# A flamingo-like block on eight cores: first attention with values that carry a column of ones, and its division moved behind the sums

## The chip, the cores and the metric

The program runs on the 8 cores of one Trainium2 chip. Each core holds 16 of the 128 sequences, 64 tokens each, so 1,024 tokens in 8 tiles of 128 tokens; no core talks to another. The metric is the device time of the slowest core in microseconds. Within a core the engines work side by side and meet by semaphores: TensorE (PE, and PEld for its weight loads), VectorE (DVE), ScalarE (ACT), GpSimd (POOL) and SyncE (SP), which issues most of the transfers.

## The reference, cut to what matters

```
x = x + tanh(g_xattn[0]) * attention(layernorm(x), ctx, ctx)      # 16 heads of 8, D = 128
x = x + tanh(g_ffn[0])   * experts(layernorm(x))                  # 32 experts of 64, top 8, and a shared one
x = x + tanh(g_xattn[1]) * attention(layernorm(x), ctx)           # 16 heads of 64
x = x + tanh(g_ffn[1])   * experts(layernorm(x))                  # 8 experts of 512, top 2

# the first attention, for each sequence b and head h
qp, kp, vp = q @ Wq.T + bq, k @ Wk.T + bk, v @ Wv.T + bv
scores = qh @ kh.T / sqrt(8)                                      # 64 x 64
out    = softmax(scores) @ vh                                     # 64 x 8
```

Everything is float32. There is no output projection in the first attention: its heads' outputs stand side by side in the 128 columns of a token.

## The kernel before

The program is four blocks, one after the other: attention_0, experts_0, attention_1 and experts_1. A block ends when all its engines have come to their ends; only then does the next begin. The change touches attention_0 and the first VectorE instructions of experts_0.

attention_0 works in N = 4 pairs of token tiles (i = 0 to 3, tiles 2i + t with t = 0, 1). A tile holds two sequences (b = 0, 1), rows 0 to 63 and 64 to 127. For one pair:

- VectorE normalizes (z, L114), TensorE turns z (turn_z, L693) into the bank `early`, and ScalarE copies it (zT, L597).
- TensorE projects keys and queries (project_qk, L703 and L700). ScalarE spreads the keys over four head groups (kz, L606) and makes four masked copies of the queries (qm, L612).
- TensorE makes the scores of 16 heads in four matmuls a tile (L717), into one of two double banks (`scores[:, t]`).
- VectorE takes each row's maximum (L522) and subtracts it (L526). ScalarE takes the exponential (L626). VectorE adds up 16 denominators and takes reciprocals (L532, L534). GpSimd multiplies the probabilities by them (L463).
- TensorE turns the probabilities, eight 128x128 transposes (turn, L727), and ScalarE copies them out in two halves (probsT, L619).
- TensorE projects the values (project_v, L708); VectorE adds the bias and lays them into `vz`, zeros beside them, so that one weight tile of 32 columns holds two heads of both sequences (L517).
- weigh_values (L741): eight matmuls a tile, 32-column weight tiles from vz against 128 columns of probsT, which give transposed heads in `late[:, 0:256]`. ScalarE copies them (keep_heads, L632). `output` (L751): eight matmuls with these as weights and a constant of zeros and ones (`place`) moving, which puts each head into its columns of the token rows, in `late[:, 256:512]`.
- VectorE's update (L539) adds gate times that to x and takes the new statistics (L61).

The order of each engine is written out by hand. The weighting lags by a pair: in pass i TensorE turns and weighs the probabilities of pair i - 1. TensorE's order in pass i is: scores (i, 0), weigh (i-2, 1), turn (i-1, 0), turn z of i + 1, output (i-2, 1), scores (i, 1), projections of i + 1, weigh (i-1, 0), turn (i-1, 1), output (i-1, 0), values of i.

Two other jobs run in these passes. ScalarE rounds chunks of the experts' weights to their high part (weights_high, L637), GpSimd subtracts to get the low part (weights_low, L468), for five chunks, and splits four chunks of the second attention's weights (L480, L482). SyncE loads the later chunks when earlier ones have been split. And the first router (class Front0) wants x of tiles 0 to 3: variance and root of it (L67 to L104), z (L114), turned (L145), logits (L162), the Sigmoid (L225), then on VectorE the choice of groups and experts (L182 to L256). For it the last pass and the end of the block have an order of their own. The last pair's update stands at the beginning of experts_0 (L981); the experts' first sum into `late` waits for it (attended_added).

## Time and profile before

| | us |
|---|---|
| median of 3 runs | 389.28 (388.32 to 462.31) |
| profiled execution | 388.21 |
| its span, slowest core (core 3) | 386.3 |
| spans of the eight cores | 378.8 to 386.3 |
| first attention's block, to the experts' first matmul | 86.8 |

| engine | busy us of the span | share |
|---|---|---|
| TensorE matmuls | 327.3 | 85% |
| TensorE weight loads | 262.5 | 68% |
| VectorE | 285.5 | 74% |
| ScalarE | 214.5 | 56% |
| GpSimd | 141.7 | 37% |

Busy shares are means over four blocks with different limits. What counts for this change is read in the first 87 us, where no engine is busy throughout, by which instruction waits for which. A matmul in float32 leaves two records, each with a weight load; a transpose leaves one. Matmul ends are modelled and overlap the next start.

### The profile page before, as it was taken

The page shows a single profiled execution, that of the slowest core. Times are in us where ns is not written, and L with a number is a line of the kernel's source. Part 1 is how long each engine was busy: PE and PEld are TensorE (multiplying, and loading weights), DVE is VectorE, ACT ScalarE, POOL GpSimd, SP SyncE. Part 2 cuts the span into 40 slices and gives each one's busy share as a digit, 9 for nine tenths or more (in the row PEclk, how much of TensorE's full clock was granted, in tenths as well). Part 3 has the DMA queues.
Part 4 walks back from the last instruction along what each step waited for, and adds up shares of the span by engine and source line. Part 5 has one row for each costly group of instructions (what it writes and reads, how often), then busy time and mean ns, then how long its engine had stood idle before and what let it go on. Part 6 is the DMA issues. An engine that isn't in the chain of part 4 may idle for free. (4 is left out here: it accounts for less than half of the span.)

```text
span 386.3 us, 7104 instructions; the slowest of 8 cores (378.8 to 386.3 us)
## 1 busy us (share of the span) xinstructions
PE 327.3 (85%) x2682; PEld 262.5 (68%) x2682; DVE 285.5 (74%) x569; ACT 214.5 (56%) x364; POOL 141.7 (37%) x107
## 2 busy tenths in 40 slices
PE   0658987649999999999996998949599899999994
PEld 0447765437786777687774977837488677888883
DVE  2587768887958758744898758898728869777776
ACT  1676775624574543554570653713647667877770
POOL 3477874541544654542093466852200000000000
PEclk9978989588999999999996998968879989999998
DMA  4830412000000000001103012200007000420000
GB/s 121 221 136 7 127 61 68 2 1 3 0 0 3 0 1 2 0 1 61 50 7 105 2 58 67 78 24 0 2 3 218 2 0 1 162 59 28 2 0 27
DMA packets 7569, 16.50 MB, mean 43 GB/s; under 512 B 2016, under 2 KB 2656, under 8 KB 7536
## 3 DMA queue, kind: packets, MB, share of 16 engines
q1 hardware_dynamic: 5952, 11.80, 10.3%
q0 software_dynamic: 1152, 4.19, 3.4%
q8 instruction: 21, 0.34, 0.4%
q10 hardware_dynamic: 432, 0.07, 0.1%
q14 instruction: 12, 0.10, 0.1%
HBM read 15.50 MB, written 0.56 MB: 42 GB/s over the span
## 5 line engine op out<-in xcount | busy, mean ns | idle before, releaser
L915 POOL TENSOR_TENSOR e_hidden_lo<-e_hidden,e_hidden_hi 128x512 fp32r<-128x512 f32 x32 | 41.6, 1301 | 52.7 <-ACT e_hidden_hi L928 52.4
L1548 ACT ACTIVATE e_active<-e_up,b_sb 128x512 f32<-128x512 f32 x64 | 44.1, 693 | 21.3 <-PE e_up L1513 19.3
L1579 DVE TENSOR_TENSOR e_hidden_lo<-e_active,e_hidden_hi 128x512 fp32r<-128x512 f32 x64 | 43.7, 691 | 16.3 <-ACT e_hidden_hi L1539 14.7
L993 DVE TENSOR_TENSOR e_raised<-e_up,e_gated 128x512 f32<-128x512 f32 (+1 forms) x34 | 23.4, 689 | 22.0 <-PE e_up L843 16.6
L938 ACT ACTIVATE e_gated<-e_gate 128x512 f32<-128x512 f32 (+1 forms) x34 | 20.2, 595 | 24.6 <-PE e_gate L843 24.5
L928 ACT ACTIVATE e_hidden_hi<-e_hidden 128x512 fp32r<-128x512 f32 x34 | 21.3, 629 | 19.4 <-DVE e_hidden L975 19.2
L1539 ACT ACTIVATE e_hidden_hi<-e_active 128x512 fp32r<-128x512 f32 x48 | 30.1, 626 | 0.0
L1110 POOL TENSOR_TENSOR a_probs<-a_probs,a_rden 128x512 f32<-128x512 f32 x16 | 16.4, 1048 | 32.0 <-DVE a_rden L1164 32.0
L1511 PE MATMUL e_up<-zT_hi,w_hi 128*128 128x512 f32 x64 | 25.9, 405 | 0.3 <-PEq L1060 0.3
L1512 PE MATMUL e_up<-zT_lo,w_hi 128*128 128x512 f32 x64 | 25.8, 403 | 0.0
L1513 PE MATMUL e_up<-zT_hi,w_lo 128*128 128x512 f32 x64 | 25.7, 402 | 0.0
L717 PE MATMUL a_scores<-a_kz,a_qm 128*128 128x256 f32 x64 | 20.5, 477 | 3.2 <-ACT a_qm L612 3.2
L1261 ACT ACTIVATE a_probs<-a_probs 128x1024 f32<-128x1024 f32 x8 | 8.5, 1061 | 24.0 <-DVE a_probs L1157 24.0
L975 DVE TENSOR_TENSOR e_hidden<-e_spread,e_raised 128x512 f32<-128x512 f32 x32 | 21.8, 680 | 0.0
L463 POOL TENSOR_TENSOR a_probs<-a_probs,a_rden 128x1024 f32<-128x1024 f32 x8 | 15.2, 1902 | 17.2 <-DVE a_rden L534 17.2
L1141 DVE COPY a_values<-a_work 128x512 f32<-128x512 f32 x16 | 10.7, 681 | 11.4 <-PE a_work L1311 11.3
L717 PEld LDWEIGHTS a_scores<-a_kz,a_qm 128*128 128x128 f32 x64 | 14.6, 239 | 6.4 <-ACT a_qm L612 3.9
L841 PE MATMUL e_gate<-zT_hi,w_hi 128*128 128x512 f32 (+1 forms) x34 | 14.4, 422 | 4.6 <-PEq L376 4.6
L1126 POOL TENSOR_TENSOR w_lo<-a_staging,w_hi 128x1024 fp32r<-128x1024 f32 x6 | 14.2, 2371 | 8.4 <-issue 8.4
L468 POOL TENSOR_TENSOR w_lo<-a_staging,w_hi 128x1280 fp32r<-128x1280 f32 x5 | 14.6, 2935 | 0.0
L1331 PEld LDWEIGHTS a_scores<-a_keys,fa_q 64*64 64x64 f32 x512 | 11.6, 182 | 4.3 <-issue 4.3
L1511 PEld LDWEIGHTS e_up<-zT_hi,w_hi 128*128 128x128 f32 x64 | 12.1, 190 | 3.6 <-issue 0.6
(259 smaller groups left out, 993.3 us busy)
## 6 DMA issues: line engine op xcount, KB each, us to landing
a_staging<-in_w_moe POOLq DMA_DIRECT2D x8, 512.0 KB, 3.9
e_spread<-f_rows SPq DMA_DIRECT2D x16, 256.0 KB, 6.5
a_staging<-in_w_moe SPq DMA_DIRECT2D x5, 640.0 KB, 6.6
fa_q<-in_w_attn SPq DMA_DIRECT2D x4, 512.0 KB, 7.3
out<-x_sb SPq DMA_DIRECT2D x2, 256.0 KB, 2.0
x_sb<-in_x SPq DMA_DIRECT2D x1, 384.0 KB, 8.2
ctxT_sb<-in_ctxT SPq DMA_DIRECT2D x1, 384.0 KB, 8.2
a_v_in<-in_v_in SPq DMA_DIRECT2D x1, 320.0 KB, 8.8
```

The lines of the kernel that those rows point to most:

```text
L717: last = pe.matmul(scores[:, t, half, :, b, :], q, kz[:, 2 * t + b, :, :], start=True, stop=True)
L915: pool.tensor_tensor(hidden_lo[:, g % RING, :], hidden[:, g % RING, :], hidden_hi[:, g % RING, :].bitcast(F32), ALU.subtract).then_inc(hid ...
L928: act.activation(hidden_hi[:, g % RING, :], hidden[:, g % RING, :], ACT.Copy, bias=0.0).then_inc(hidden_hi_ready, 1)
L938: act.activation(gated[0:m, g % 2, :], gate[0:m, g % 2, :], ACT.Silu, bias=0.0).then_inc(gated_ready, 1)
L975: dve.tensor_tensor(hidden[:, g % RING, :], spread[:, j % 2, :], raised[:, g % 2, :], ALU.mult).then_inc(hidden_ready, 1)
L993: dve.tensor_tensor(raised[0:m, g % 2, :], up[0:m, g % 2, :], gated[0:m, g % 2, :], ALU.mult).then_inc(raised_ready, 1)
L1511: pe.matmul(up[:, q % 4, :], w_hi, z_hi, start=True, stop=False)
L1512: pe.matmul(up[:, q % 4, :], w_hi, z_lo, start=False, stop=False)
L1513: pe.matmul(up[:, q % 4, :], w_lo, z_hi, start=False, stop=True).then_inc(up_mm, 1)
L1539: act.activation(hidden_hi[:, g % RING, :], active[:, g % 4, :], ACT.Copy, bias=0.0).then_inc(hi_ready, 1)
L1548: act.activation(active[:, q % 4, :], up[:, q % 4, :], ACT.Gelu, bias=s.b1[:, q:q + 1]).then_inc(active_ready, 1)
L1579: dve.tensor_tensor(lo, active[:, g % 4, :], hi.bitcast(F32), ALU.subtract).then_inc(lo_ready, 1)
```

## The change

- Values: project_v now keeps the natural order of columns, and VectorE writes value plus bias for both sequences in one instruction, into `values_and_one`, nine columns a head, of which the ninth is 1 (set once by GpSimd). `place`, the reordering of Wv and the zeroed vz are gone.
- weigh_values: for each head and sequence one matmul, probabilities (64 keys x 64 queries) as weights, nine columns of values and ones moving: 32 a tile, 64 records. The result stands in token rows in `late`, with the sum of the unnormalized probabilities in the ninth column. Denominators, normalize on GpSimd, keep_heads and output are gone.
- update: VectorE takes the reciprocal of the 32 sums of a pair, multiplies, and adds gate times the mean to x, now from SBUF. The same three stand at the start of experts_0 for the last pair.
- The order of TensorE, VectorE and ScalarE is new: probabilities are turned in the pass of their own scores, and the weighting lags by half a pair. `front`, the router's bank, is `early` instead of scores.

```diff
+    def add(self, dve, k):
+        dve.reciprocal(self.over[:, :, :, :], self.sums[:, :, :, 8:9])
+        dve.drain()
+        return dve.tensor_tensor(self.mean[:, :, :, :], self.sums[:, :, :, 0:8],
+                                 self.over[:, :, :, :].broadcast_to([P, 2, HEADS, 8]), ALU.mult)
+
+    def into_x(self, dve, k):
+        xt = self.s.x[:, 2 * k:2 * k + 2, :]
+        dve.drain()
+        dve.scalar_tensor_tensor(out=xt, in0=self.mean[:, :, :, :].rearrange("p t h d -> p t (h d)"),
+                                 scalar=self.s.gates[:, 0:1], in1=xt, op0=ALU.mult, op1=ALU.add)
...
         @block.gpsimd
...
             for i in range(N):
-                normalize(i)
                 weights_low(i)
                 if i < N - 1:
                     attention_parts(i + 1)
             weights_low(N)
...
         @block.vector
             def values(k):
                 dve.wait_ge(v_mm, k + 1)
...
+                v = early[:, 0:2 * P].rearrange("p (t h d) -> p t h d", t=2, d=8)
+                bias = bv[:, :].rearrange("p (h d) -> p h d", d=8).unsqueeze(1).broadcast_to([P, 2, HEADS, 8])
+                dve.tensor_tensor(values_and_one[:, k % 2, :, :, 0:8], v, bias, ALU.add).then_inc(v_ready, 1)
...
             def update(k):
                 dve.wait_ge(y_mm, 2 * k + 2)
...
+                s.weighted.add(dve, k).then_inc(y_read, 1)
+                s.weighted.into_x(dve, k)
                 dve.drain()
                 s.ln.statistics(dve, 2 * k, 2)
...
             for i in range(N):
                 if i > 0:
-                    denominators(i - 1, 1)
-                if i == 1:
+                    values(i)
+                softmax_top(i, 0)
+                softmax_shift(i, 0)
+                if i == N - 1:
+                    f0.low_part(dve, 0, front)
+                softmax_top(i, 1)
+                softmax_shift(i, 1)
+                if i == 0:
                     dve.wait_ge(loaded_too, 16 * len(then))
...
+                    values(0)
+                if i > 0 and i < N - 1:
+                    update(i - 1)
+                if i == N - 2:
                     s.ln.variance(dve, 0, 4)
...
                     s.ln.scale(dve, 0, 4)
                     f0.normalize(dve, 0)
                 if i + 2 < N:
                     normalize_pair(i + 2)
...
             f0.score_groups(dve, 0)
             f0.count_before(dve)
+            update(N - 2)
             f0.mask_scores(dve)
             f0.take_top8(dve)
             f0.over_their_sum(dve)
...
         @block.scalar
...
             for i in range(N):
...
                 if i + 1 < N:
                     normalized_transposed(i + 1)
...
+                if i == N - 1:
+                    f0.high_part(act, 0, front)
                 exponential(i, 0)
                 if i + 1 < N:
+                    queries(i + 1)
+                keep_turned(i, 0)
+                if i == N - 1:
+                    f0.score(act, 0, front)
+                exponential(i, 1)
+                if i + 1 < N:
                     keys(i + 1)
...
+                keep_turned(i, 1)
+                weights_high(i)
             weights_high(N)
...
         @block.tensor
             def turn_z(k):
                 pe.wait_ge(z_ready, k + 1)
-                if k > 1:
-                    pe.wait_ge(v_ready, k - 1)
+                if k > 0:
+                    pe.wait_ge(v_ready, k)
...
             def project_v(k):
+                pe.wait_ge(q_ready, k + 1)
+                pe.wait_ge(k_ready, k + 1)
...
             def weigh_values(i, t):
...
                 if t == 0:
                     pe.wait_ge(v_ready, i + 1)
                     if i > 0:
-                        pe.wait_ge(x_new, i)
+                        pe.wait_ge(y_read, i)
+                pe.wait_ge(pT_ready, 4 * i + 2 * t + 2)
                 for half in range(2):
...
+                    for g in range(4):
+                        for r in range(2):
+                            head, at = 4 * g + 2 * half + r, (4 * half + g) * P + r * S
+                            for b in range(2):
+                                rows = slice(S * b, S * b + S)
+                                last = pe.matmul(late[rows, 9 * (HEADS * t + head):9 * (HEADS * t + head) + 9],
+                                                 probsT[rows, t, at:at + S], values_and_one[rows, i % 2, t, head, :],
+                                                 start=True, stop=True)
                 last.then_inc(y_mm, 1)
...
             for i in range(N):
+                if i > 0:
+                    project_v(i)
                 score(i, 0)
...
+                if 0 < i < N - 1:
                     turn_z(i + 1)
...
+                if i == N - 1:
+                    pe.wait_ge(v_ready, N)
+                    f0.turn_z(pe, 0, front)
                 score(i, 1)
                 if i == 0:
                     pe.wait_ge(loaded_too, 16 * len(then))
+                    project_v(0)
+                    turn_z(1)
                 if i + 1 < N:
                     project_qk(i + 1)
                 if i > 0:
...
+                    weigh_values(i - 1, 1)
+                turn(i, 0)
+                if i == N - 1:
+                    pe.wait_ge(rest_loaded, 16 * len(rest))
+                    f0.logits(pe, 0, front)
+                weigh_values(i, 0)
+                turn(i, 1)
             weigh_values(N - 1, 1)
...
 # experts_0, VectorE
             f0.split_weights(dve, 0, f0.masked[:, :, :])
...
+            s.weighted.add(dve, PAIRS - 1).then_inc(attended_added, 1)
+            s.weighted.into_x(dve, PAIRS - 1)
             dve.drain()
             s.ln.statistics(dve, NT - 2, 2)
```

## Rows read from the trace of the kernel before

**Rows 1.** The head of the page.
```profile
span 386.3 us, 7104 instructions; the slowest of 8 cores (378.8 to 386.3 us)
```

**Rows 2.** Table by stretches: busy us and instructions per engine, clock, DMA.
```profile
66.00:88.00 22.00, 11.67 (x95) 9.16 (x96) 18.71 (x51) 10.04 (x15) 9.68 (x4) 0.73 0.00 1
88.00:176.00 88.00, 85.62 (x381) 65.91 (x381) 63.01 (x148) 46.53 (x81) 41.65 (x32) 0.99 0.00 1
```

**Rows 3.** The timeline (start us, us, operation): first row maximum of each pass.
```profile
18.45 1.23 DVE L522 TENSOR_REDUCE a_top<-a_scores 128x16 f32<-128x1024 f32 x1 [0.85 <-PE a_scores L717]
...
30.54 1.23 DVE L522 TENSOR_REDUCE a_top<-a_scores 128x16 f32<-128x1024 f32 x1 [1.49 <-PE a_scores L717]
...
42.47 1.23 DVE L522 TENSOR_REDUCE a_top<-a_scores 128x16 f32<-128x1024 f32 x1
...
55.57 1.23 DVE L522 TENSOR_REDUCE a_top<-a_scores 128x16 f32<-128x1024 f32 x1 [0.83 <-PE a_scores L717]
```

**Rows 4.** The timeline, the tail of first attention and the first expert matmul.
```profile
75.27 5.92 POOL L468 TENSOR_TENSOR w_lo<-a_staging,w_hi 128x1280 fp32r<-128x1280 f32 x2
75.37 3.07 DVE L182 TENSOR_TENSOR larger<-f_groups 128x256 f32<-128x256 f32 x1
...
81.55 0.43 DVE L189 TENSOR_TENSOR equal<-equal,tri_sb 128x256 f32<-128x256 f32 x1
...
86.13 0.29 DVE L256 TENSOR_TENSOR f_masked<-f_masked,f_total 128x128 f32<-128x128 f32 x1 [0.38 <-issue]
...
86.79 0.77 PE L841 MATMUL e_gate<-zT_hi,w_hi 128*128 128x512 f32 x1 [4.62 <-PEq L376]
```

**Rows 5.** Groups of instructions by line, 0 to 88 us.
```profile
L534 DVE RECIPROCAL a_rden<-a_den 128x16 f32<-128x16 f32 x8 | 2.0, 253 | 0.6
...
L626 ACT ACTIVATE a_probs<-a_below_top 128x1024 f32<-128x1024 f32 x8 | 8.5, 1063 | 3.8 <-DVE a_below_top L526 3.8
...
L612 ACT ACTIVATE a_qm<-a_early,a_bq_masked,a_qk_in 128x256 f32<-128x256 f32 x16 | 7.8, 566 | 0.1
...
L619 ACT ACTIVATE a_probsT<-a_turned 128x512 f32<-128x512 f32 x16 | 8.9, 602 | 1.5 <-PE a_turned L727 1.5
...
L606 ACT ACTIVATE a_kz<-a_early,a_qk_in 32x256 f32<-32x256 f32 x12 | 5.6, 466 | 1.5 <-PE a_early L700 1.4
...
L637 ACT ACTIVATE w_hi<-a_staging 128x1280 fp32r<-128x1280 f32 x5 | 6.3, 1277 | 0.0
```

**Rows 6.** The timeline, bursts of TensorE within the passes.
```profile
34.30 0.59 PE L700 MATMUL a_early<-a_zT,a_qk_in 128*128 128x256 f32 x2
...
35.40 1.09 PE L727 MATMUL a_turned<-ident_sb,a_probs 128*128 128x128 f32 x8
...
39.26 0.71 PE L708 MATMUL a_early<-a_v_in,ctxT_sb 128*128 128x128 f32 x4 [1.00 <-ACT a_qm L612]
...
39.80 1.89 PE L717 MATMUL a_scores<-a_kz,a_qm 128*128 128x256 f32 x8
```

**Rows 7.** TensorE's timeline: bursts with small weight tiles or few columns.
```profile
43.44 0.97 PE L751 MATMUL late<-a_v_in,a_heads 128*64 128x64 f32 x16
...
224.29 1.16 PE L1353 MATMUL a_scores<-a_pT,a_values 64*64 64x64 f32 x64
...
268.16 0.96 PE L162 MATMUL a_work<-f_router,zT 128*128 128x8 f32 x8
```

**Rows 8.** The timeline, VectorE's root and normalizations for the router.
```profile
65.31 0.16 DVE L92 TENSOR_SCALAR ln_rstd<-ln_var 128x4 int32<-128x4 int32 x1
...
67.94 1.11 DVE L114 TENSOR_SCALAR z<-x_sb,ln_mean,ln_rstd 128x128 f32<-128x128 f32 x4
```

**Rows 9.** The timeline, ScalarE: the table load ahead of the Sigmoid.
```profile
71.17 1.28 ACT L225 ACT_TABLE_LOAD   x1
```

**Rows 10.** The timeline, TensorE's first work after the idle time in the tail.
```profile
69.11 0.92 PE L145 MATMUL a_scores<-ident_sb,z 128*128 128x128 f32 x4 [3.89 <-DVE z L114]
...
72.03 1.89 PE L162 MATMUL a_scores<-f_router,zT 128*128 128x32 f32 x8 [2.00 <-DVE zT_lo L155]
```

More of the change, by code:

```diff
@@ L368, in keep_q, with __init__ @@
         act.activation(self.q[:, 2 * c:2 * c + 2, :], bank, ACT.Copy, bias=0.0).then_inc(self.q_ready, 1)
+class Weighted:
+    def __init__(self, nc, s, ctx):
+        self.s = s
+        self.sums = s.late[:, 0:2 * 9 * HEADS].rearrange("p (t h d) -> p t h d", t=2, d=9)
+        self.over = ctx.enter_context(nc.sbuf_tensor("weighted_over", [P, 2, HEADS, 1], F32))
+        self.mean = ctx.enter_context(nc.sbuf_tensor("weighted_mean", [P, 2, HEADS, 8], F32))
+    def add(self, dve, k):
[8 more added lines that the diff above has]
+                                 scalar=self.s.gates[:, 0:1], in1=xt, op0=ALU.mult, op1=ALU.add)
 def attention_0(nc, s, a):
@@ L581, in _ @@
                     normalize_pair(i + 2)
-                denominators(i, 0)
-            f0.low_part(dve, 0, front)
-            denominators(N - 1, 1)
-            update(N - 2)
-            values(N - 1)
             f0.score_groups(dve, 0)
             f0.count_before(dve)
+            update(N - 2)
             f0.mask_scores(dve)
@@ L705, in project_v @@
             def project_v(k):
+                pe.wait_ge(q_ready, k + 1)
+                pe.wait_ge(k_ready, k + 1)
                 for t in range(2):
                     tile = 2 * k + t
-                    last = pe.matmul(early[:, t * P:(t + 1) * P], s.ctxT[:, tile * P:(tile + 1) * P], wv, start=True, stop=True)
+                    last = pe.matmul(early[:, t * P:(t + 1) * P], s.ctxT[:, tile * P:(tile + 1) * P], wv[:, :], start=True, stop=True)
                 last.then_inc(v_mm, 1)
             def score(i, t):
-                if 2 * i + t > 1:
+                if i > 0:
                     pe.wait_ge(shifted, 2 * i + t - 1)
@@ L735, in weigh_values @@
                     if i > 0:
-                        pe.wait_ge(x_new, i)
+                        pe.wait_ge(y_read, i)
+                pe.wait_ge(pT_ready, 4 * i + 2 * t + 2)
                 for half in range(2):
-                    pe.wait_ge(pT_ready, 4 * i + 2 * t + half + 1)
-                    for q in range(4):
-                        pr = 4 * half + q
-                        last = pe.matmul(late[32 * q:32 * q + 32, half * P:half * P + P], vz[:, i % 2, t, pr, :, :].rearrange("p b c -> p (b c)"),
-                                         probsT[:, t, pr * P:(pr + 1) * P], start=True, stop=True)
-                last.then_inc(heads_mm, 1)
-            def output(k, t):
-                pe.wait_ge(heads_ready, 2 * k + t + 1)
-                y = late[:, 2 * P + t * P:2 * P + (t + 1) * P].rearrange("p (g r d) -> p g r d", r=2, d=8)
-                for b in range(2):
-                    for r in range(2):
-                        for half in range(2):
-                            last = pe.matmul(y[64 * b:64 * b + 64, :, r, :], heads[:, t, half, r, :],
-                                             place[:, b, half, :, r, :], start=(half == 0), stop=(half == 1))
+                    for g in range(4):
[6 more added lines that the diff above has]
+                                                 start=True, stop=True)
                 last.then_inc(y_mm, 1)
@@ L1677, in build @@
         s.late = ctx.enter_context(nc.psum_tensor("late", [P, 512], F32))
+        s.weighted = Weighted(nc, s, ctx)
         with nc.sbuf_tensor("pick0", [P, E0, I0], F32R) as s.pick0:
```

138 lines of the change are left out of this document (22 added, 116 removed).

## The prediction, made before the changed kernel was timed

> **What bounds the kernel now.** I read four views of the slowest core. The page's head gives the span: 386.3 us, in a profiled run of 388.2 us, so 1.9 us lie around the span; the median of the runs shown is 389.3, 1.1 above that run [rows 1]. The table by stretches shows what kind of stage each is [rows 2]: from 88 to 176 us (first experts) the matmuls are busy 97% of the time, while from 66 to 88 us, the end of first attention, TensorE is busy 11.7 of 22 us and VectorE 18.7. The experts begin only when every engine has left first attention, so a microsecond saved there is a microsecond of the span, and nothing later hides it or gives it back. The timeline then gives the four passes over pairs of tiles, which I mark by the first row maximum (L522): 18.45, 30.54, 42.47 and 55.57 us [rows 3]. The passes last 12.1, 11.9 and 13.1 us, and from the last mark to the first expert matmul at 86.79 it is 31.2 us. In that tail VectorE comes last: 86.13 + 0.29 = 86.42 [rows 4]. Two like comparisons there (L182, L183), of which the first stands in the rows, take 3.1 us each beside GpSimd's last weight splits (L468, two in 5.92 us), where a multiplication of the same shape with GpSimd idle takes 0.43 (L189): 5.3 us are waiting.
>
> **What is removed.** Eight normalizations on GpSimd, eight sums with their reciprocals on VectorE, eight copies of heads on ScalarE, eight output bursts on TensorE (0.97 us each) and the old value bursts [rows 5, 7]. Little of it is time of the stage by itself: a pass is a loop through four engines, and the edit also writes a new order, without the lag of one pair. So I lay out the new order on the rows.
>
> **The new burst.** A tile's weighted values are now 32 matmuls with a 64x64 weight tile and 9 moving columns, 64 records. No such burst exists before. From [rows 7]: with some 0.2 us off for the end of the last one, 64-column loads on one and the same tile start every 0.77/15 = 50 ns; 128-column loads with 8 moving columns every 0.76/7 = 110 ns, so it is the load that costs, about in proportion to its columns; 64 records over four 64x64 tiles of the array start every 0.96/63 = 15 ns. The new burst alternates between two tiles only, rows and columns 0 to 63 and 64 to 127. I take half of 50 ns, 25, so 64 x 25 + 200 = 1.8 us. The bounds are 1.16 (as over four tiles) and 3.4 (no overlap at all).
>
> **A regular pass.** The loop is: maximum and subtraction on VectorE (2 x 1.225), then on ScalarE in its order exp (1.06), queries (7.8 us of busy time over four passes, 1.95), copy of the turned probabilities (8.9 over eight, 1.1), exp (1.06), keys (5.6 over three, 1.87), then TensorE's value projection and first scores, 39.26 to 41.69, 2.43 [rows 3, 5, 6]. Sum 11.9, say 12.0 with semaphores. TensorE's own work is 0.71 (values), 2 x 1.89 (scores), 0.3 (turn z, two transposes of which L727's 1.09 has eight), 1.18 (projections), 2 x 1.09 (turned probabilities), 8.15, less about 0.15 for each of six bursts whose end overlaps the next (0.54 from the first start of [rows 6]'s value projection to the scores, against 0.71 busy): 7.3. With two new bursts of 1.65 by the same count it is 10.6: hidden under 12.0, with 1.4 to spare. Pass 1: 12.0 against 11.9, **+0.1**.
>
> In pass 2 VectorE has most: four softmax instructions 4.9; the update, now four instructions, reciprocal of 32 (0.25 for 16, so 0.4), product and addition 0.45 each (a shape between L189's 0.43 and what a PSUM operand adds), statistics 0.5, with drains 2.0; variance, seven small instructions, 1.0; the root's eleven from 65.31 to 67.94, 2.6; four normalizations 1.1; values 0.45 [rows 4, 5, 8]. That is 12.05, 12.4 with waits, against 13.1: **-0.7**. The addition now reads mean and x both from SBUF, where L539 read PSUM, so it can wait for GpSimd as L182 did; but GpSimd, which starts its splits of that pass at ScalarE's rounding just before it, is about through by then: I take nothing, and 2 us as the upper bound (the wait of L182 is 2.6). The Trainium skill speaks against this edit (SBUF — State Buffer, Who interferes with whom): a VectorE instruction with two SBUF inputs contends with a GpSimd instruction that reads SBUF. By it the wait falls wherever the two overlap, which agrees with [rows 4].
>
> **Pass 0.** Here the new order costs. ScalarE's first instruction of the pass copies the turned z of pair 1; TensorE turns it only after VectorE has read the values of pair 0, which VectorE does after all four softmax instructions. Both exps, long ready, stand behind that wait. From 18.45: softmax 4.9, values 0.45, turn 0.45, copy 0.4, projections 1.25, queries 1.95, copy 1.1, exp 1.06, keys 1.87, values and scores 2.43, semaphores 0.3: 16.2. TensorE idles some 3 us inside it, and in this stretch of before it also ran partly at 1.2 GHz; I add 1.0. 17.2 against 12.1: **+5.1** (bounds 4.1 and 7).
>
> **The tail.** From the last mark T. TensorE: z of the router T to 0.8, scores of the last tile to 2.45, values (2,1) to 4.3, turned (3,0) to 5.3, router logits to 6.3. ScalarE: the last half copy to 5.85, then the Sigmoid. Before, no exp followed it; now exp (3,1) does, so a third table load is on the path: 1.28 + 0.28 to the scores at 7.4 [rows 9], then 1.28 + 1.06 for the exp, to 9.75. VectorE: sums of groups, two comparisons and count_before, 0.29 + 4 x 0.43 + drains 0.3, with GpSimd idle: 9.75; reciprocal and product of pair 2 to 10.65. Only then may TensorE write the next sums, so its burst (3,0) starts at 10.7, and the turn (3,1), the copy and both late weight roundings are queued behind it. TensorE has idled 4.4 us by then. Before, soon after an idle 3.9 us in this same tail, it ran at 1.2 GHz: eight router logit records took 1.89, against 0.96 for the eight of a later router [rows 7, 10]. I take that level: burst 3.6, turn 1.95, half copy 0.6, rounding 1.26, and GpSimd's last two splits 5.92 [rows 4, 5]: T + 24.0, with 0.35 to the experts' first matmul (as from 86.42 to 86.79) 24.35. All at 2.4 GHz, burst 1.8 and turn 1.09, it would be 21.7. VectorE itself is done at T + 15.6 (10.65, addition and statistics 1.1, and the 3.85 us from the end of count_before to 86.42). Against 31.2: **-6.85**. GpSimd, not VectorE, now ends the stage, with splits whose inputs landed long before.
>
> At the experts' start VectorE has 0.85 us more to do (reciprocal and product for the last pair) before its first product, but TensorE's first six expert products are queued ahead of the one that needs it: nothing, and 0.85 if that cover were gone. The smaller loads (v_in was 320 KB, now 64 KB) and one shorter memset lie ahead of work that waits for other loads (TensorE starts at the first ones): nothing, and at most 1 us gained.
>
> **Sum.** +5.1 + 0.1 - 0.7 - 6.85 = -2.35, on 388.2: 385.9 for a profiled run, and on the median 389.3: **387.0 us**. Two per cent, about what a measurement of this kernel tells from no change, is 7.8 us, so I forecast no change that counts.
>
> **Rivals.**
> A. The two tiles don't overlap: slower. Both tiles write the same bank (late), and their rows differ; in the four-tile burst, tiles of different rows wrote different banks, so [rows 7] doesn't exclude that they go one after the other, at 50 ns, 3.4 us a burst. TensorE then needs 7.3 + 6.7 = 14.0 in a pass and becomes the bound: +2.0 and +1.6 for passes 1 and 2, +1.5 in pass 0, in the tail +1.6 for burst (2,1) and +3.2 for (3,0) at the low clock. Sum +9.9: 397. It starts to bite at 2.4 us a burst ((12.0 - 7.3)/2). Chance 0.13.
> The rule for this is in the Trainium skill (TensorEngine Tiling (Array Packing), Restrictions and Gotchas): different row tiles can't access the same PSUM bank at the same time. By it the sum is A's, by the rows mine. Against the rule stands that the two tiles write different partitions; no run here shows which holds.
> B. TensorE falls to 1.2 GHz within the passes. 66 to 88 us of before had 0.73 [rows 2]. At 0.75 the 10.6 us of a pass are 14.1: +2.1 and +1.7, and pass 0 +1: 391.8. For it: more short waits in the new order. Against: a pass leaves few gaps. Chance 0.2.
> C. All goes well: burst 1.2 us and 2.4 GHz in the tail and pass 0, -1.0 - 2.65 - 0.7 more: 382.6. Chance 0.2. With a DMA or a wait that I put too long it passes 2%.
> D. The tail is not shortened, as something that I hold free (the last two splits' landing, the weights' rounding) is late by 5 us: 392. The queue has the last load wait for GpSimd's third split, some 10 us ahead of need. Chance 0.05.
> My own case keeps 0.42, with a range of 384 to 390. The range that holds 8 in 10 is 381.5 to 396. Faster by over 2% (under 381.5): 0.12, from the far end of C. Slower by over 2% (over 397): 0.13, from half of A and from B with D. Within: 0.75.
>
> **What would show it.** Marks of L522's successor near 18.5, 35.6, 47.6 and 60, and the first expert matmul near 84.4. A value burst of 64 records in 1.8 us; 3.4 there is A. In pass 0 ScalarE idle until 24 us, ended by a turn. Group comparisons at 0.43 us. GpSimd last in the stage. The forecast fails most easily by the burst, by the clock of the tail, or by pass 0, where one wait holds three engines.

## The result and the profile after

The changed kernel takes 391.9 us in the median, the kernel before 388.6 beside it on the same chip: ratio 1.009, 95% interval 1.006 to 1.012. By 2% that is no change, but it is a loss of 3.3 us and not the gain of 2.3 that the forecast had. 391.9 lies in the range of 8 in 10, outside my own case's 384 to 390, and on the figure of rival B (391.8), though counted from the kernel before, B stood at +2.5 us and the measured loss is 3.3. Medians are over all runs of a kernel; ratios leave out runs in which part of the chip ran slower than the rest, so the two can differ, and where too few runs are left no ratio is given.

The profiled run took 390.4 us. The page and the table by stretches of its slowest core, core 2 (columns as in [rows 2]; the stretches are passes 0 to 2, the tail and the experts):

```profile
span 388.4 us, 7588 instructions; the slowest of 8 cores (382.3 to 388.4 us)
...
16.00:36.00 20.00, 14.75 (x116) 12.59 (x115) 6.55 (x9) 9.50 (x17) 8.13 (x7) 0.83 0.21 59
36.00:50.00 14.00, 13.11 (x167) 12.14 (x166) 7.03 (x12) 9.26 (x16) 4.23 (x4) 0.76 0.26 86
50.00:64.00 14.00, 12.84 (x173) 11.69 (x172) 10.62 (x32) 9.35 (x16) 6.37 (x4) 0.88 0.15 50
64.00:88.00 24.00, 15.25 (x229) 14.09 (x227) 12.00 (x35) 12.12 (x15) 11.61 (x5) 0.68 0.08 28
88.00:176.00 88.00, 85.35 (x374) 66.14 (x375) 62.95 (x150) 45.41 (x79) 40.37 (x31) 0.97 0.00 1
```

TensorE is busy 13.1 of 14 us in pass 1 at a granted clock of 0.76; the forecast had it busy 10.6 us at full clock. The experts' stretch is as in [rows 2]. Against [rows 3] stand these marks, from VectorE's timeline:

```profile
16.57 1.23 DVE L531 TENSOR_REDUCE a_top<-a_scores 128x16 f32<-128x1024 f32 x1 [2.59 <-PE a_scores L702]
...
35.63 1.23 DVE L531 TENSOR_REDUCE a_top<-a_scores 128x16 f32<-128x1024 f32 x1 [2.55 <-PE a_scores L702]
...
64.24 1.22 DVE L531 TENSOR_REDUCE a_top<-a_scores 128x16 f32<-128x1024 f32 x1 [1.30 <-PE a_scores L702]
```

I took the same marks on all eight cores, of this kernel and of each experiment. Medians over the cores, us (a tail runs from the last mark to the first expert matmul; each column is a median of its own, so a line need not add up):

| kernel | first mark | pass 0 | pass 1 | pass 2 | tail | span |
|---|---|---|---|---|---|---|
| before | 17.2 | 11.7 | 11.6 | 13.1 | 31.3 | 382.6 |
| forecast (slowest core) | 18.5 | 17.2 | 12.0 | 12.4 | 24.35 | - |
| after | 16.7 | 19.0 | 13.6 | 13.85 | 24.1 | 386.5 |
| busy_gaps | 17.0 | 16.9 | 12.2 | 12.25 | 24.5 | 380.3 |
| half_the_heads | 17.0 | 17.8 | 13.3 | 13.6 | 22.1 | 380.3 |
| one_tile_at_a_time | 17.0 | 21.9 | 21.0 | 21.0 | 29.2 | 407.8 |
| old_order | 17.4 | 11.6 | 10.9 | 13.7 | 36.4 | 386.3 |
| values_0_first | 18.1 | 13.5 | 13.6 | 13.85 | 24.1 | 382.6 |
| update_first | 16.7 | 19.1 | 13.6 | 13.8 | 19.8 | 381.2 |
| roundings_first | 16.8 | 18.7 | 13.5 | 13.8 | 20.7 | 380.4 |
| three_orders | 17.7 | 13.5 | 14.7 | 14.65 | 17.9 | 377.6 |
| all_four | 17.7 | 11.7 | 12.2 | 13.0 | 18.0 | 370.3 |

After minus before: first mark -0.5, passes +7.3, +1.95 and +0.75, tail -7.2, together +2.3; what follows first attention is +0.7. The tail came as forecast (24.1 for 24.35), and each of the three passes is 1.4 to 1.8 us longer than forecast. TensorE's timeline shows where, in pass 1 of core 2:

```profile
38.34 2.04 PE L727 MATMUL late<-a_values_and_one,a_probsT 64*64 64x9 f32 x64
40.30 1.09 PE L712 MATMUL a_turned<-ident_sb,a_probs 128*128 128x128 f32 x8
42.28 3.58 PE L727 MATMUL late<-a_values_and_one,a_probsT 64*64 64x9 f32 x64 [0.89 <-ACT a_probsT L622]
45.80 1.97 PE L712 MATMUL a_turned<-ident_sb,a_probs 128*128 128x128 f32 x8
47.56 1.06 PE L693 MATMUL a_early<-a_wv,ctxT_sb 128*128 128x128 f32 x4
48.41 2.02 PE L702 MATMUL a_scores<-a_kz,a_qm 128*128 128x256 f32 x8
```

The same burst takes 2.04 us and, behind 0.89 us of idle time, 3.58; the turn takes 1.09 and 1.97. These are the clock's two levels, 2.4 and 1.2 GHz. Core 2 is the extreme, with a pass 1 of 14.8 us. On the seven other cores, whose pass 1 took 13.5 to 13.6, the burst behind the same 0.89 us still ran in 2.04 to 2.17, and the low level came in the turn behind it, as here on core 5:

```profile
42.21 2.04 PE L727 MATMUL late<-a_values_and_one,a_probsT 64*64 64x9 f32 x64 [0.89 <-ACT a_probsT L622]
44.18 1.42 PE L712 MATMUL a_turned<-ident_sb,a_probs 128*128 128x128 f32 x8
45.39 1.06 PE L693 MATMUL a_early<-a_wv,ctxT_sb 128*128 128x128 f32 x4
46.24 2.87 PE L702 MATMUL a_scores<-a_kz,a_qm 128*128 128x256 f32 x8
```

ScalarE, which has stood first in the loop by the forecast, waits for that turn (core 2):

```profile
47.01 0.60 ACT L622 ACTIVATE a_probsT<-a_turned 128x512 f32<-128x512 f32 x1 [2.15 <-PE a_turned L712]
```

The tail, against [rows 4]:

```profile
74.35 0.42 DVE L383 TENSOR_TENSOR weighted_mean<-late,weighted_over 128x256 f32<-128x256 f32 x1
...
74.88 3.59 PE L727 MATMUL late<-a_values_and_one,a_probsT 64*64 64x9 f32 x64 [4.71 <-DVE weighted_mean L383]
...
82.23 5.72 POOL L481 TENSOR_TENSOR w_lo<-a_staging,w_hi 128x1280 fp32r<-128x1280 f32 x2 [12.19 <-ACT w_hi L633]
...
88.30 0.77 PE L808 MATMUL e_gate<-zT_hi,w_hi 128*128 128x512 f32 x1 [3.66 <-PEq L398]
```

GpSimd is last, 0.35 us ahead of the experts; the comparison L182, 3.07 us in [rows 4], takes 0.43.

### The profile page after: what moved, and what is told of

It reads as the page before. It is cut to its first block and busy times, and to the rows that moved or that the text cites. A ratio compares the mean times of both kernels' runs of the same rounds, so it can differ in the third digit from the quotient of the medians.

```text
span 388.4 us, 7588 instructions; the slowest of 8 cores (382.3 to 388.4 us)
## 1 busy us (share of the span) xinstructions
PE 334.1 (86%) x2938; PEld 276.1 (71%) x2938; DVE 266.0 (68%) x557; ACT 212.5 (55%) x357; POOL 125.7 (32%) x99
## 5 line engine op out<-in xcount | busy, mean ns | idle before, releaser
L895 ACT ACTIVATE e_hidden_hi<-e_hidden 128x512 fp32r<-128x512 f32 x34 | 21.3, 628 | 19.7 <-DVE e_hidden L942 19.4
L727 PE MATMUL late<-a_values_and_one,a_probsT 64*64 64x9 f32 x512 | 22.0, 224 | 9.6 <-ACT a_probsT L622 4.9
L727 PEld LDWEIGHTS late<-a_values_and_one,a_probsT 64*64 64x64 f32 x512 | 21.3, 174 | 11.7 <-issue 10.6
L702 PE MATMUL a_scores<-a_kz,a_qm 128*128 128x256 f32 x64 | 19.1, 455 | 3.2 <-ACT a_qm L613 3.2
L702 PEld LDWEIGHTS a_scores<-a_kz,a_qm 128*128 128x128 f32 x64 | 14.7, 241 | 6.4 <-ACT a_qm L613 3.9
L808 PE MATMUL e_gate<-zT_hi,w_hi 128*128 128x512 f32 (+1 forms) x34 | 14.7, 432 | 3.7 <-PEq L398 3.7
L622 ACT ACTIVATE a_probsT<-a_turned 128x512 f32<-128x512 f32 x16 | 9.1, 600 | 11.9 <-PE a_turned L712 11.9
```

Of the source, the lines that this page charges most:

```text
L702: last = pe.matmul(scores[:, t, half, :, b, :], q, kz[:, 2 * t + b, :, :], start=True, stop=True)
L727: last = pe.matmul(late[rows, 9 * (HEADS * t + head):9 * (HEADS * t + head) + 9], probsT[rows, t, at:at + S], values_and_one[rows, i % 2, ...
L895: act.activation(hidden_hi[:, g % RING, :], hidden[:, g % RING, :], ACT.Copy, bias=0.0).then_inc(hidden_hi_ready, 1)
```

## The experiments

Ratios are to the kernel before, on the same chip, with 95% intervals.

**One tile after the other.** Does the burst overlap its two tiles (rival A)? The loops are exchanged and nothing else:

```diff
-                for half in range(2):
-                    for g in range(4):
-                        for r in range(2):
-                            for b in range(2):
+                for b in range(2):
+                    for half in range(2):
+                        for g in range(4):
+                            for r in range(2):
```

> The order within a burst alone is changed: the 16 heads of rows 0 to 63 first, then those of rows 64 to 127, instead of alternating. If the two tiles overlap when they alternate, though they write one bank, a burst grows from 2.04 to 3.3 us (64 records at 50 ns) and each pass by about 1.3 us. If they do not overlap as it is (the rule of the shared bank), the order makes no difference: 2.0 us.

Measured: 413.3 us, one run. Its bursts on TensorE's timeline, core 2:

```profile
61.99 4.04 PE L727 MATMUL late<-a_values_and_one,a_probsT 64*64 64x9 f32 x64
...
68.71 6.57 PE L727 MATMUL late<-a_values_and_one,a_probsT 64*64 64x9 f32 x64 [0.78 <-ACT a_probsT L622]
```

Shortest 3.69 us against 2.04, at the low clock 6.57 against 3.59. So two tiles in turn do overlap, although both write one bank: a record starts every 31 ns (2.04 less 0.1 over 63) in place of 57 to 63. Rival A didn't happen. Had it, passes of 21 us would have been the price, far above its forecast 14: with a longer burst TensorE also spends most of a pass at the low level (granted clock 0.67 in pass 1 of core 2, 38 to 59 us).

**Half the heads.** What does the burst's length cost? 16 matmuls of 18 columns in place of 32 of 9; every odd head's values are weighted with its even neighbour's probabilities.

```diff
-                        for r in range(2):
+                        for r in range(1):
...
-                                last = pe.matmul(late[rows, 9 * (HEADS * t + head):9 * (HEADS * t + head) + 9],
-                                                 probsT[rows, t, at:at + S], values_and_one[rows, i % 2, t, head, :],
+                                last = pe.matmul(late[rows, 9 * (HEADS * t + head):9 * (HEADS * t + head) + 18],
+                                                 probsT[rows, t, at:at + S], values_and_one[rows, i % 2, t, head:head + 2, :].rearrange("p h d -> p (h d)"),
```

> Changes what is computed: odd heads are weighted with their even neighbour's probabilities, so a burst has 16 matmuls of 18 moving columns (32 records) in place of 32 of 9. Theory 1, that in each pass the way copy (i,0), value burst (i,0), turn (i,1), value projection, scores is the longer one: a burst shrinks from 2.04 to about 1.1 us and each pass from 13.6 to about 12.5, the first expert matmul comes about 5 us earlier (three passes, two bursts in the tail on the way to GpSimd's splits; more where the clock also stays up), ratio to before about 0.995. Rival, that the bursts are hidden and a pass is bound by ScalarE's order alone, as I had it in the prediction: passes stay at 13.6 and only the tail gives 1.8 us, ratio about 1.004.

Measured: 385.1 us, ratio 0.9975 (0.9951 to 0.9999). A burst takes 1.11 or 1.90 us, so a record with 18 moving columns starts every 33 ns at the full level, hardly later than one with 9. Core 2:

```profile
43.12 1.90 PE L727 MATMUL late<-a_values_and_one,a_probsT 64*64 64x18 f32 x32 [1.78 <-ACT a_probsT L622]
44.95 1.97 PE L712 MATMUL a_turned<-ident_sb,a_probs 128*128 128x128 f32 x8
46.71 1.06 PE L693 MATMUL a_early<-a_wv,ctxT_sb 128*128 128x128 f32 x4
47.56 2.85 PE L702 MATMUL a_scores<-a_kz,a_qm 128*128 128x256 f32 x8
```

With bursts of half the length pass 1 is only 0.3 us shorter, and pass 2 too, where theory 1 had 1.1: the shorter burst leaves a longer wait (1.78 for 0.89), the clock falls behind it all the same, and the scores stay slow longer (2.85 for 2.02). In passes 1 and 2 the length is not the main cost. It does count elsewhere: pass 0 is 1.2 us shorter and the tail 2.0.

**Busy gaps.** The clock by itself: TensorE gets work while it would wait ahead of burst (i, 0). The products' result is never read.

```diff
                     if i > 0:
                         pe.wait_ge(y_read, i)
+                    if i < N - 1:
+                        for _ in range(2 if i else 4):
+                            pe.matmul(late[:, 0:2 * P], s.ident[:, :], s.ctxT[:, 0:2 * P], start=True, stop=True)
                 pe.wait_ge(pT_ready, 4 * i + 2 * t + 2)
```

> In the gap in which TensorE waits for the copied probabilities, ahead of burst (i,0), it makes two more products of 128x256 (four in pass 0) whose results are overwritten. Theory 1 (the passes are longer than forecast because TensorE is granted 1.2 GHz from turn (i,1) to the next scores): the granted clock of 25 to 60 us rises from about 0.8 to 0.95 or more, and each pass falls from 13.6 to about 12.6; stage 3 us shorter. Theory 2 (the clock doesn't follow from that gap): clock and passes stay as they are, or the passes grow by what the extra products stick out of the gap, up to 0.5 us each.

Measured: 386.2 us, ratio 0.9971 (0.9950 to 0.9993). The same stretch as above with ScalarE's keys, and the table by stretches for passes 1 and 2:

```profile
40.12 1.10 PE L722 MATMUL late<-ctxT_sb,ident_sb 128*128 128x256 f32 x4
41.15 2.04 PE L730 MATMUL late<-a_values_and_one,a_probsT 64*64 64x9 f32 x64
...
41.59 1.89 ACT L606 ACTIVATE a_kz<-a_early,a_qk_in 32x256 f32<-32x256 f32 x4
...
43.12 1.09 PE L712 MATMUL a_turned<-ident_sb,a_probs 128*128 128x128 f32 x8
44.05 0.61 PE L693 MATMUL a_early<-a_wv,ctxT_sb 128*128 128x128 f32 x4
44.49 1.89 PE L702 MATMUL a_scores<-a_kz,a_qm 128*128 128x256 f32 x8
...
34.00:46.40 12.40, 12.29 (x177) 10.76 (x176) 7.58 (x12) 9.33 (x17) 6.30 (x4) 1.00 0.30 92
46.40:58.60 12.20, 12.05 (x174) 10.27 (x172) 10.63 (x32) 9.26 (x16) 6.25 (x4) 1.00 0.19 61
```

Work was only added, and passes 1 and 2 fell to 12.2 and 12.25 us, the forecast's 12.0 and 12.4, with a burst that is still 2.04. Pass 1 fell so on all eight cores, pass 2 on six. The products themselves take 0.25 us of it: from the mark to burst (1, 0) it is 6.90 us, and 6.65 in after. That is the whole difference between the forecast and the result in these two passes.

Pass 0 fell to 16.9 us in the median, near the forecast's 17.2, but not in the forecast's way. The 17.2 are 16.2 at the full clock and 1.0 for the low one. Here the clock still fell on most cores, behind TensorE's wait for the values, which nothing fills (3.35 us on core 2; granted clock 0.90 from 17 to 34 us). On cores 1 and 7, where it was 1.00, pass 0 took 15.7.

**The old order with the new arithmetic.** Is the new order the loss? All that computes is from after; the sequence of each engine is that of before, with only its normalizations, sums, copies of heads and output bursts taken out (the diff is against the kernel before).

```diff
...
-                normalize(i)
                 weights_low(i)
...
             for i in range(N):
-                if i > 0:
-                    denominators(i - 1, 1)
...
-                if i > 0:
-                    keep_heads(i - 1, 0)
...
                     turn(i - 1, 1)
-                    output(i - 1, 0)
...
```

> The order of the kernel before with the arithmetic of the change: no denominators, no normalization, no heads copy and no output burst, the values with ones, the division by VectorE, but probabilities turned and weighted a pair later, the router's z and logits in the last pass as before. Theory 1 (the arithmetic saves, the new order costs): passes of about 11.5 to 12 us, comparisons of the router at 0.43 us as GpSimd is through by then, the first expert matmul near 78 us instead of 85 before and 87 with the change, ratio to before about 0.98. Rival (the bursts themselves cost what the change lost, by their length and the clock): passes of 13 us and more, stage end at 84 or later, ratio 0.995 or above.

Measured: 392.9 us, ratio 1.017 (1.014 to 1.021). The expectation that it gains fell. Passes 0 and 1 did what was hoped (pass 1 even 10.1 us on four cores; core 2, one of them, had a granted clock of 1.00 there), pass 2 did not (13.7), and the tail grew by 5.1 us. VectorE, GpSimd and TensorE, timeline of core 2:

```profile
63.66 6.16 DVE L114 TENSOR_SCALAR z<-x_sb,ln_mean,ln_rstd 128x128 f32<-128x128 f32 x4
...
63.49 5.72 POOL L481 TENSOR_TENSOR w_lo<-a_staging,w_hi 128x1280 fp32r<-128x1280 f32 x2 [6.87 <-ACT w_hi L632]
...
77.40 3.59 PE L730 MATMUL late<-a_values_and_one,a_probsT 64*64 64x9 f32 x64 [0.78 <-ACT a_probsT L621]
...
83.57 3.58 PE L730 MATMUL late<-a_values_and_one,a_probsT 64*64 64x9 f32 x64 [0.69 <-ACT a_probsT L621]
87.48 0.76 PE L814 MATMUL e_gate<-zT_hi,w_hi 128*128 128x512 f32 x1 [0.33 <-PEq L398]
```

In before, GpSimd's normalizations held its splits back until 75.27, 19.7 us behind the last mark, where they met the comparisons [rows 4]. Freed of them it starts the splits 12.2 us behind the mark (51.31 on this core), onto VectorE's four normalizations, 6.16 us for the 1.11 of [rows 8]: 5.05 us. VectorE itself gets them back, as its comparisons now run alone (L182 0.43 us), and is done 29.7 us behind the mark, where it was 30.9 in before. But TensorE turns the router's z only behind the normalizations, and everything it has queued behind them comes 5.05 us later: its last burst, with both bursts at the low level, ends at 87.15, and the experts start 0.33 us behind it. Without the 5.05 us TensorE would be done 30.8 us behind the mark and the tail be that of before (an estimate from these rows). So the contention is the growth, and the long bursts at the low clock are why nothing hides it. The new order as a whole isn't the loss: against the old order with the same arithmetic it buys 12.3 us in the tail (24.1 for 36.4) and pays 10.2 in the passes, 7.4 of them in pass 0.

**Values of pair 0 first.** The named cause of pass 0. On VectorE and on TensorE the values go ahead of the second tile's work:

```diff
+                if i == 0:
+                    dve.wait_ge(loaded_too, 16 * len(then))
+                values(i)
                 softmax_top(i, 0)
...
                 score(i, 0)
+                if i == 0:
+                    pe.wait_ge(loaded_too, 16 * len(then))
+                    project_v(0)
                 if i < N - 1:
                     turn_z(i + 1)
```

> The changed kernel with the values of pair 0 projected by TensorE right behind score(0, 0), and added by VectorE ahead of softmax_top(0, 0), so that they no longer stand between the scores of pair 0 and the queries of pair 1. Theory 1 (pass 0 is long because turn_z(1), and with it everything ScalarE and TensorE do for pair 1, waits for values(0), which VectorE ran only at 21.5 us, behind both comparisons and shifts of pair 0): turn_z(1) comes some 4 us earlier, pass 0 falls from 19.0 us by 2.5 to 4 us in the median over the cores, the other passes and the tail stay (13.6, 13.9 and 24.1 us); ratio to the kernel before near 1.000. Theory 2 (pass 0 is long because the second group of loads lands late): wv is loaded with the second group, VectorE now waits for it ahead of its first comparison, the first mark moves later by as much as pass 0 gets shorter, and the ratio stays near 1.009. A third outcome that would speak for the clock: pass 0 gets shorter by 4 us, the gap that let TensorE fall to 1.2 GHz there closes, and burst (0, 0) takes 2.0 us and not 2.7.

Measured: 388.7 us, ratio 1.003 (1.000 to 1.005). Pass 0 falls by 5.5 us to 13.5, more than expected, but 1.4 us come back ahead of the first mark: VectorE now waits for the values' projection before its first maximum, so a part of theory 2 holds. Burst (0, 0) took 2.04 us on five cores, which was so on two in after, and 3.5 to 3.6 on three: the third outcome came in part.

**Update first.** In the tail, pair 2's mean ahead of the router's groups:

```diff
+            update(N - 2)
             f0.score_groups(dve, 0)
             f0.count_before(dve)
-            update(N - 2)
```

> The changed kernel with update(2) on VectorE ahead of score_groups and count_before. Burst (3, 0) of the changed kernel waited 4.71 us for weighted_mean, which VectorE computed behind the group scores, which themselves waited for the sigmoid on ScalarE. Theory 1 (the tail's end is set by that chain: mean of pair 2, burst (3, 0), turn (3, 1), its copies, two weight roundings of ScalarE, the splits of GpSimd): the mean is computed at once behind the last shift, burst (3, 0) starts some 4.1 us earlier, the tail falls from 24.1 to 19 to 20.3 us, the router's comparisons come 1 us later and stay off the path, ratio near 0.998. Theory 2 (the end is set by the weights' transfers or by GpSimd's own work, the chain only ends near it): the burst starts earlier and the tail stays within 1 us of 24.1. If the shorter idle also keeps TensorE at 2.4 GHz there, the bursts take 2.04 and not 3.59 us, and the tail falls by some 2 us more.

Measured: 385.9 us, ratio 0.9985 (0.9966 to 1.0004). Tail 19.8 us, 4.3 less, as theory 1 has it. Of the hope on the clock the first half came, for burst (3, 0), and the second did not. Core 0, and behind it core 2:

```profile
69.71 2.04 PE L727 MATMUL late<-a_values_and_one,a_probsT 64*64 64x9 f32 x64 [0.49 <-DVE weighted_mean L383]
73.17 1.97 PE L712 MATMUL a_turned<-ident_sb,a_probs 128*128 128x128 f32 x8 [1.42 <-ACT a_probs L629]
...
68.95 3.59 PE L727 MATMUL late<-a_values_and_one,a_probsT 64*64 64x9 f32 x64 [0.18 <-DVE weighted_mean L383]
```

On seven cores the burst ran at the full level behind a wait of 0.5 us; on core 2 the wait is 0.18 us in place of 4.71, and the burst runs at the low clock all the same. The tail is 19.8 or 19.9 us on all of them: the next turn waits for ScalarE's exp, which comes behind two table loads, so the burst's length is hidden there. The last burst (3, 1) took 3.6 us on all eight.

**Roundings first.** The last two weight roundings fill ScalarE's wait of 5.5 us:

```diff
+                if i == N - 1:
+                    weights_high(i)
+                    weights_high(N)
                 keep_turned(i, 1)
-                weights_high(i)
-            weights_high(N)
+                if i < N - 1:
+                    weights_high(i)
```

> The changed kernel with the last two weight roundings of ScalarE ahead of its last copy of turned probabilities, in the 5.5 us in which it stood idle. Theory 1 (GpSimd's two splits, 5.72 us behind the second rounding, are what the first expert matmul waits for, and TensorE's last burst had been done 3.5 us earlier): the splits end before the last burst, which now sets the end: tail from 24.1 to 20.5 to 21 us, ratio near 1.000. Theory 2 (the roundings wait for their weights, or the splits slow VectorE, which shares with GpSimd, by as much): the last copy comes later than before, tail 23 us or more.

Measured: tail 20.7 us, 3.3 less (theory 1). Its four runs took 388.1 to 397.6 us, from which no ratio is given, so the expected 1.000 is not shown and the reading rests on the marks. The price of meeting GpSimd shows here too, but off the path (core 2; VectorE's L236 takes 0.29 in after):

```profile
75.81 2.88 DVE L236 TENSOR_TENSOR f_masked<-f_scored,rank_sel 128x128 f32<-128x128 f32 x1
...
82.47 0.76 PE L811 MATMUL e_gate<-zT_hi,w_hi 128*128 128x512 f32 x1 [0.33 <-PEq L398]
```

**All four edits.**

> The changed kernel with all four edits: values of pair 0 first, update(2) first, the last roundings first, and the extra 128x256 products ahead of burst (i, 0) of pairs 0 to 2 that keep TensorE busy through the wait. If the four costs are independent links of one chain they add up: passes near 13.5, 12.2 and 12.3 us in place of 19.0, 13.6 and 13.9, tail near 17 us in place of 24.1, together some 15 us less than the changed kernel, a median near 377 us and a ratio of 0.965 to 0.975. If they hide one another (the weights' transfers, or GpSimd's splits, become the bound as soon as the stage is shorter), the tail stays above 20 us and the ratio is 0.98 or more.

Measured: ratio 0.975 (0.971 to 0.979), which rests on two of its six runs; the profiled one took 377.6 us, and the median over all six is 385.0, not the expected 377. Passes 11.7, 12.2 and 13.0, tail 18.0: together 15.6 us less than after, of 18.2 that the four took from passes and tail one by one (5.5, 4.3, 3.3 and 5.1), less the 1 us by which the first mark is later. By that ratio this kernel is 2.5% under the one before.

**The three moves without the products**, timed on another chip.

> The changed kernel with the three moves (values of pair 0 first, update(2) first, the last roundings first) and without the extra products. With all four edits the ratio was 0.9751, passes 11.7, 12.2 and 13.0 us and tail 18.0 us. If the products' part is the clock in the passes alone, here the passes are near 13.5, 13.6 and 13.9 us and the tail stays near 18 us: 4 us more than with them, ratio 0.983 to 0.988. If the three moves make the products needless (their waits close the gaps in which the clock fell), the passes are as short as there and the ratio is 0.975 to 0.98.

Passes 13.5, 14.7 and 14.65 us, tail 17.9. The moves don't make the products needless: against all_four the passes are 5.95 us longer and the tail is the same. How much of that is the products' is less sure, as all_four ran on the other chip. Passes 1 and 2 are a microsecond above the 13.6 and 13.85 that after and values_0_first had there, with which it would be the expected 4 us. The median, 385.5 against 391.5 for before on this chip, is 6 us less; no ratio is given.

**A burst in the gap.** Does useful work do the same? Burst (i-1, 1) goes behind turn (i, 0):

```diff
-                if i > 0:
-                    weigh_values(i - 1, 1)
                 turn(i, 0)
+                if i > 0:
+                    weigh_values(i - 1, 1)
```

> The changed kernel with TensorE's burst (i-1, 1) behind turn (i, 0) and no longer ahead of it: it fills, with work of the stage's own, the wait for ScalarE's copies of turn (i, 0), in which the changed kernel's TensorE stood idle and behind which it ran at 1.2 GHz. Theory 1 (the wait ahead of burst (i, 0) is what lets the clock fall, and any work in it does as the extra products did): passes 1 and 2 fall from 13.6 and 13.9 us to 12.2 to 12.5, bursts there take 2.04 us; pass 0 has no earlier burst and stays near 19.0; ratio 0.998 to 1.002. Theory 2 (the wait only moves: burst (i, 0) still waits for VectorE's update(i-1), which now comes behind a later burst, and a wait of some 1 us is enough for the clock to fall): passes 1 and 2 stay within 0.5 us of 13.6 and 13.9, ratio near 1.009. The passes of the three orders without it are the comparison.

> The three moves with burst (i-1, 1) behind turn (i, 0) in place of the extra products. If useful work in the wait keeps the clock as the products do (theory 1 of that move), passes 1 and 2 are near 12.2 us, pass 0, whose wait nothing fills, is 11.7 to 13.5 us, the tail is 17 to 18.5 us and the ratio 0.975 to 0.98. If it only moves the wait (theory 2), the passes are those of the three moves alone, 13.6 and 13.9 us, and the ratio is 0.983 to 0.988.

Both lost: passes 1 and 2 take 16.3 and 17.6 us alone, 16.8 and 17.6 with the moves; medians 402.9 and 393.7, against 391.5 for before on that chip. TensorE, core 4, of the first of the two:

```profile
38.89 1.09 PE L712 MATMUL a_turned<-ident_sb,a_probs 128*128 128x128 f32 x8 [0.95 <-ACT a_probs L629]
39.91 2.04 PE L727 MATMUL late<-a_values_and_one,a_probsT 64*64 64x9 f32 x64
42.96 3.15 PE L727 MATMUL late<-a_values_and_one,a_probsT 64*64 64x9 f32 x64 [1.01 <-issue]
```

The burst covered ScalarE's copy, but the next one also needs VectorE's mean of that burst's sums: 2.04 us of burst and 1.01 of waiting now stand on the loop, and TensorE waits 0.95 us in a new place, for the exp. Neither theory had the 3 us; theory 2 had the mechanism.

## Why the prediction was wrong

The forecast was a change too small to count, with a small gain in it; it is that small, but a loss. Step by step:

- **The step that failed** is "hidden under 12.0, with 1.4 to spare" for TensorE's 10.6 us in a regular pass, with the forecast's full clock there. The clock fell in every pass (0.83, 0.76 and 0.88 in passes 0 to 2 of core 2), and the pieces that it slowed are on the loop. The spare was counted over a pass, where it has to be counted between two waits: between the copy (i, 0) and the value projection, which waits for TensorE's turn (i, 1) and for ScalarE's keys alike. By the forecast's own numbers ScalarE needs 1.06 + 1.87 = 2.93 us there and TensorE 1.8 + 0.93 = 2.73: 0.2 to spare, not 1.4. In busy_gaps the keys end at 43.48 and the projection starts at 44.05, right behind the turn, which the products delay by only 0.25: nothing is left. So what the low level adds between the copy and the mark goes into the pass. On core 2 that is 1.55 for a whole burst, 0.9 for the turn and 0.45 for the projection, and pass 1 is 2.7 us above busy_gaps; on core 5 it is 0.3 for the turn, 0.45 for the projection and 1.0 for the scores, and pass 1 is 1.4 above (the products' 0.25 is most of the rest in both). Rival B had the clock, at 0.2, with +2.1 and +1.7 for passes 1 and 2 where +1.6 and +1.4 were measured against the forecast. That its sum met the result is partly luck: it priced the whole 10.6 us of a pass at 0.75, so that TensorE's total became the bound, while a stretch between two waits was slowed. Its objection, "a pass leaves few gaps", was the misjudgement: one gap of 0.9 us, at one place, was enough, and filling it gave the time back.
- **The burst**: 1.8 us forecast, 2.04 measured, 31 ns a record and not 25. Halving the time of one tile was the right idea. By busy_gaps the 0.24 us cost under 0.3 us a pass. Rival A's price, which the prediction put beside the Trainium skill's rule (TensorEngine Tiling (Array Packing), Restrictions and Gotchas) that different row tiles can't access one PSUM bank at the same time, did not come: with both tiles in one bank, 2.04 us in turn stand against 3.69 one after the other. Whether the two tiles ever write at the same moment, which is what the rule forbids, no run shows; that the records overlap does not need it.
- **Pass 0**: +5.1 forecast, +7.3 measured. The links were sized well: at the full clock they were summed to 16.2 us, and the two cores of busy_gaps that kept it took 15.7. The term that was mis-sized is the 1.0 for the low clock, which cost some 3.3 (19.0 less 15.7). The named cause of the length, the turn behind the values behind four softmax instructions, is confirmed by moving the values: 5.5 us. ScalarE ended its idle 8.2 us at 22.5, by a turn, where 24 was forecast.
- **Pass 2**: -0.7 forecast, +0.75 measured, -0.85 in busy_gaps, where VectorE on core 2 works through the pass without a wait, as forecast.
- **The tail**: -6.85 forecast, -7.2 measured. Each link held: the mean as the end of TensorE's wait (4.71 us), the low clock (3.59 for 3.6), GpSimd last. Two edits each took one link out and gained 4.3 and 3.3 us.
- **Nothing at the experts**: +0.7 us is in all that follows first attention; no run tells what it is. In the experiments of the table, which leave that code as it is in after, the same median lies between 296.1 and 298.3 us, so the step from 297.8 to 298.5 need not be the change's doing.
- That 2 us of contention for the new update could come were held as a bound: L389 took 0.48 to 0.49 us throughout after, up to 0.75 in busy_gaps, and 2.2 to 2.5 in 11 of 16 cases behind the marks of pairs 2 and 3 in old_order, on core 2 beside a split of GpSimd's (L495, 54.27 to 56.63): the contention exists, but after has none there.

A sign of it was to be had in the kernel before, whose table by stretches (core 3, passes 0 to 2) has this, and I had read only the stretches of [rows 2]:

```profile
18.00:30.00 12.00, 7.28 (x27) 5.82 (x26) 9.18 (x12) 7.25 (x12) 9.11 (x7) 0.79 0.40 139
30.00:42.00 12.00, 10.20 (x92) 8.36 (x90) 8.53 (x11) 9.30 (x17) 8.61 (x6) 0.92 0.28 75
42.00:55.00 13.00, 11.20 (x102) 8.93 (x90) 9.76 (x14) 10.37 (x19) 10.70 (x6) 0.90 0.22 76
```

The clock was below full in passes that I forecast as full.

## What to carry to other kernels

Count spare time between two waits of a loop, not over its whole length, and price the pieces that stand on the loop at TensorE's low clock too, wherever it waits ahead of them (here 0.9 us were enough). Work freed from an engine doesn't only shorten it: ask what its next work will now meet (in old_order GpSimd's splits moved 7.5 us nearer to the mark and met VectorE's normalizations, for 5 us). In a stage that ends at a barrier, follow the chain behind the last wait; two moves of a few lines in its order took 6.2 us off the tail (24.1 to 17.9).

## What was not expected of the hardware

- Records on two 64x64 tiles on different rows and columns, both writing one bank, overlap: 31 ns a record in turn, 57 to 63 one tile after the other.
- Adding work sped the stage up by 5.1 us in the sum of the medians of the passes (46.5 to 41.4), with a granted clock of 1.00 in passes 1 and 2 of core 2, in place of 0.76 and 0.88.
- A wait doesn't always bring the clock down, and it can fall without one. Behind 0.5 us burst (3, 0) of update_first ran at the full level on seven cores, and behind 1.80 us burst (0, 0) of values_0_first did on five. On core 2 of update_first the level had fallen before the wait of 0.18 us, in the router's products (L162 took 1.28 us there and 0.98 on core 0). And in all_four it fell in one pass of cores 2 and 4 in which TensorE's rows show no wait. On core 4 the turn before stood at full speed and the products behind it did not:

```profile
35.97 2.04 PE L731 MATMUL late<-a_values_and_one,a_probsT 64*64 64x9 f32 x64
37.94 1.09 PE L713 MATMUL a_turned<-ident_sb,a_probs 128*128 128x128 f32 x8
39.14 1.84 PE L723 MATMUL late<-ctxT_sb,ident_sb 128*128 128x256 f32 x4
40.90 3.59 PE L731 MATMUL late<-a_values_and_one,a_probsT 64*64 64x9 f32 x64
```

What the engine did just before, in both, was a burst on 64x64 tiles and a turn (and, in update_first, the router's 32-column products). Why the clock fell there is open.
